# A mixture of experts and a top-half attention: the shared expert's units spread over all router batches, and the result rows put back inside the next batch

### What does this kernel compute?

```python
def experts(xt):                      # 4096 tokens, D = 256, I = 512, E = 8, two experts a token
    scores = softmax(xt @ gate_w.T)
    _, idx = top_k(scores + gate_b, 2)
    comb = (take(scores, idx)[..., None] * one_hot(idx, E)).sum(1)
    for e in range(E):
        h = swiglu((xt @ w1[e] + b1[e]) * (xt @ w3[e] + b3[e]))
        routed += comb[:, e, None] * (h @ w2[e] + b2[e])
    shared = swiglu((xt @ sw1 + sb1) * (xt @ sw3 + sb3)) @ sw2 + sb2
    return routed + shared

def select(x):                        # per sequence: 256 of 512 tokens, 16 heads of 16
    gate = sigmoid((x @ Wg)[..., 0])
    _, idx = top_k(gate, 256)
    a = x[idx]
    q, k, v = a @ Wq, a @ Wk, a @ Wv
    o = softmax(q @ k.T / 4) @ v @ Wo
    return zeros_like(x).at[idx].set(o * gate[idx])

x = x + experts(layernorm(x))
...
x = x + select(layernorm(x))
```

### What was edited?

In the experts stage the shared expert's 64 units are counted through. Each of the eight router batches now carries five of them (`FILL = (2, 2, 1)`: two ahead of the logits, two behind, one behind the turning of the weights), batch 0 all of its first four behind its logits; 24 units are left behind the routing. A batch's second matmul follows two units later, after the next batch's units 0 and 1. The 71 clears are dealt out: ten are issued before the loads of batch 2's rows, and ten or eleven after each further load.

In the select stage the first group's scores of batch `b` move to the end of the step before: the first half ahead of the output projection, the second behind it, with the turning of the next batch's rows between. Spreading back and adding the rows are cut in two halves and move into the next step, one half behind the first and one behind the second group of the next batch. The gate column gets a third buffer.

```diff
         SHARED_U = BATCH * NU
+        FILL = (2, 2, 1)
+        FILLED = sum(FILL)
...
             sp.wait_ge(zero_set, 1)
-            for n in range(NB):
-                sp.dma_start(xs_d[n * BLK:(n + 1) * BLK, 0:DEST], blank[:, :]).then_inc(zeroed, 16)
+
+            def clear_blocks(n0, n1):
+                for n in range(n0, n1):
+                    sp.dma_start(xs_d[n * BLK:(n + 1) * BLK, 0:DEST], blank[:, :]).then_inc(zeroed, 16)
+
+            share = NB // (BATCH - 1)
+            clear_blocks(0, share)
             sp.wait_ge(c_loaded, 16 * N_CONST)
             sp.dma_start(xs_d[:, DEST:DEST + 1].rearrange("(n p) c -> p n c", p=P), dest[:, 2 * NT:2 * NT + NB].bitcast(F32).unsqueeze(2),
                          allow_slow_non_contiguous=True).then_inc(zeroed, 16)
             for b in range(2, BATCH):
                 sp.wait_ge(acc0, b - 1)
                 sp.dma_start(xin[:, b % 2, :, :], tok(x_in, b)).then_inc(x_loaded[b % 2], 16)
+                clear_blocks((b - 1) * share, b * share if b < BATCH - 1 else NB)
 
             sp.wait_ge(eid_ready, 1)
...
 
-            def up(i, first, last):
-                if i == 0 and first == 0:
-                    pe.wait_ge(ws_loaded, 64)
-                if first == 0:
-                    pe.wait_ge(xT_ready, i + 1)
-                for n in range(first, last):
+            def units(first, last):
+                for u in range(first, last):
+                    i, n = u // NU, u % NU
                     c, part = n // 2, n % 2
-                    u = i * NU + n
+                    if u == 0:
+                        pe.wait_ge(ws_loaded, 64)
+                    if n == 0:
+                        pe.wait_ge(xT_ready, i + 1)
+                    if n == 2 and i:
+                        down(i - 1)
                     if u >= 2:
                         pe.wait_ge(prod_ready, u - 1)
                     for w, bank in ((w1[SH], 2 * (n % 2)), (w3[SH], 2 * (n % 2) + 1)):
...
             for b in range(BATCH):
+                u = b * FILLED
                 hidden(b)
-                if b >= LAG:
-                    up(b - LAG, 0, 3)
-                logits(b)
-                if b >= LAG:
-                    up(b - LAG, 3, 6)
+                if b == 0:
+                    logits(b)
+                    units(u, u + FILL[0] + FILL[1])
+                else:
+                    units(u, u + FILL[0])
+                    logits(b)
+                    units(u + FILL[0], u + FILL[0] + FILL[1])
                 turn(b)
-                if b >= LAG:
-                    up(b - LAG, 6, NU)
+                units(u + FILL[0] + FILL[1], u + FILLED)
                 bias2(b)
-                if b >= LAG:
-                    down(b - LAG)
             pe.wait_ge(both_ready, 1)
             pe.wait_ge(acc0, BATCH)
             for x in range(2):
                 m = pe.matmul(ps[:, 6 + x, 0:E * NT], lower[:, x, :], both[:, :, :], start=True, stop=True)
             m.then_inc(prefix_p, 1)
-            for i in range(BATCH - LAG, BATCH):
-                up(i, 0, NU)
-                down(i)
+            units(BATCH * FILLED, SHARED_U)
+            down(BATCH - 1)
 
             pe.wait_ge(pos_ready, 1)
 
...
 
-            def up(i, first, last):
-                if i == 0 and first == 0:
-                    dve.wait_ge(ws_loaded, 64)
-                if first == 0:
-                    link2.start(i)
-                for n in range(first, last):
-                    unit(i * NU + n, n, i * HT + n // 2, ps[:, 2 * (n % 2) + 1, :], b13[SH], hid[:, i % 2, n // 2, :], SEQ)
-                if last == NU:
-                    link2.end()
+            def units(first, last):
+                for u in range(first, last):
+                    i, n = u // NU, u % NU
+                    if u == 0:
+                        dve.wait_ge(ws_loaded, 64)
+                    if n == 0:
+                        link2.start(i)
+                    unit(u, n, i * HT + n // 2, ps[:, 2 * (n % 2) + 1, :], b13[SH], hid[:, i % 2, n // 2, :], SEQ)
+                    if n == NU - 1:
+                        link2.end()
...
             def down(i):
...
             for b in range(BATCH):
-                if b >= LAG:
-                    up(b - LAG, 0, 3)
+                u = b * FILLED
+                if b:
+                    units(u, u + FILL[0])
                 shift(b)
-                if b >= LAG:
-                    up(b - LAG, 3, 5)
+                if b:
+                    units(u + FILL[0], u + FILL[0] + 1)
                 route(b)
                 if b + 1 < BATCH:
                     norm(b + 1)
-                if b >= LAG:
-                    up(b - LAG, 5, NU)
+                units(u + (FILL[0] + 1 if b else 0), u + FILLED)
                 begin(b)
-                if b >= LAG:
-                    dve.wait_ge(acc0, b - LAG + 1)
-                    down(b - LAG)
 
             place_ = Chain(dve, s3, 14)
...
-                up(i, 0, NU)
-                down(i)
+            units(BATCH * FILLED, SHARED_U)
+            down(BATCH - 1)
...
 
-            def scores(a, n):
-                if n == 0:
+            def score_half(a, n, half):
+                for j in range(ST_):
+                    for i in (2 * half, 2 * half + 1):
+                        m = pe.matmul(ps[:, i, j * SEL:(j + 1) * SEL], qT[rows(i), a % 2, n, j * P:(j + 1) * P], kT[rows(i), a % 2, n, :],
+                                      start=True, stop=True, skip_group_check=True)
+                m.then_inc(s["sp"], 1)
+
+            def first_scores(a, half):
+                if half == 0:
                     pe.wait_ge(s["kT"], 2 * a + 2)
                     if a:
                         pe.wait_ge(s["on"], a)
-                        pe.wait_ge(s["oT"], a)
-                        pe.wait_ge(s["o2"], a)
+                elif a:
+                    pe.wait_ge(s["oT"], a)
+                    pe.wait_ge(s["o2"], a)
+                score_half(a, 0, half)
+
+            def scores(a, n):
                 for half in (0, 1):
-                    if n:
-                        pe.wait_ge(s["ex"], a * PAIRS + 2 * n - 1 + half)
-                    for j in range(ST_):
-                        for i in (2 * half, 2 * half + 1):
-                            m = pe.matmul(ps[:, i, j * SEL:(j + 1) * SEL], qT[rows(i), a % 2, n, j * P:(j + 1) * P], kT[rows(i), a % 2, n, :],
-                                          start=True, stop=True, skip_group_check=True)
-                    m.then_inc(s["sp"], 1)
+                    pe.wait_ge(s["ex"], a * PAIRS + 2 * n - 1 + half)
+                    score_half(a, n, half)
...
 
-            def spread_back(a):
+            def spread_back(a, part):
                 pe.wait_ge(s["o2"], a + 1)
-                for t in range(TT):
+                if part and spread_bank(a, 0) == spread_bank(a, 1):
+                    pe.wait_ge(s["outd"], a + 1)
+                for t in (2 * part, 2 * part + 1):
                     for j in range(ST_):
-                        m = pe.matmul(ps[:, 4 + t // 2, t % 2 * DIM:(t % 2 + 1) * DIM], pselT[:, a % 2, j, t * P:(t + 1) * P], o2[:, j, :],
+                        m = pe.matmul(ps[:, spread_bank(a, part), t % 2 * DIM:(t % 2 + 1) * DIM], pselT[:, a % 2, j, t * P:(t + 1) * P], o2[:, j, :],
                                       start=(j == 0), stop=(j == ST_ - 1))
                 m.then_inc(s["outp"], 1)
 
             for a, b in steps:
-                if a is not None:
-                    scores(a, 0)
-                if b is not None:
+                if a is None:
                     turn_h(b)
-                if a is not None:
+                else:
+                    if a:
+                        spread_back(a - 1, 0)
                     max_rows(a, 0)
                 if b is not None:
                     gate(b)
@@ -2317,7 +2333,10 @@
                 if b is not None:
                     gate_column(b)
                 if a is not None:
-                    scores(a, 1), max_rows(a, 1), scores_turned(a, 1), values(a, 0), scores(a, 2)
+                    scores(a, 1)
+                    if a:
+                        spread_back(a - 1, 1)
+                    max_rows(a, 1), scores_turned(a, 1), values(a, 0), scores(a, 2)
                 if b is not None:
                     select(b), turn_select(b, 0)
                 if a is not None:
@@ -2339,7 +2358,16 @@
                 if b is not None:
                     project_v(b)
                 if a is not None:
-                    turn_out(a), project_out(a), spread_back(a)
+                    turn_out(a)
+                if b is not None:
+                    first_scores(b, 0)
+                if a is not None:
+                    project_out(a)
+                if b is not None:
+                    if b + 1 < BATCH:
+                        turn_h(b + 1)
+                    first_scores(b, 1)
```

(77 more changed lines are left out.)

### Where does the old version spend its time?

The page is one execution under the profiler, slowest core; times in us unless marked ns, Lnnn a source line. Parts: engine busy times, 40 slices in busy tenths (PEclk is TensorE's granted clock), DMA queues, the critical chain, the costliest instruction groups (busy, mean ns, idle before and its releaser), DMA issues. The chain is left out here.

```text
span 3485.6 us, 47976 instructions
## 1 busy us (share of the span) xinstructions
PE 2991.6 (86%) x17674; PEld 2232.9 (64%) x17674; DVE 2349.6 (67%) x5745; ACT 1279.4 (37%) x2513; POOL 186.8 (5%) x181
## 2 busy tenths in 40 slices
PE   4999954888999999995488999999899989478887
PEld 2656542544599999993257676776767678355554
DVE  6877723455477777777578887888888784354552
ACT  2343311222244444442254535445453542133332
POOL 0000000003411010110000000000000000000000
PEclk8999976999999999997699999999999997699988
DMA  2000045002299999996201111111111100100000
GB/s 68 13 25 19 7 120 67 13 6 100 94 320 315 326 317 323 318 317 216 90 26 38 37 62 47 41 37 38 40 51 46 47 20 1 64 13 25 13 19 13
DMA packets 203644, 326.80 MB, mean 94 GB/s; under 512 B 37449, under 2 KB 157522, under 8 KB 202258
## 3 DMA queue, kind: packets, MB, share of 16 engines
q1 hardware_dynamic: 196930, 305.97, 26.6%
q0 software_dynamic: 6480, 17.77, 1.3%
HBM read 275.18 MB, written 48.50 MB: 93 GB/s over the span
## 5 line engine op out<-in xcount | busy, mean ns | idle before, releaser
L767 PE MATMUL ex_ps<-ex_xbT,ex_w 128*128 128x128 f32 x4544 | 530.3, 275 | 0.5 <-issue 0.5
L767 PEld LDWEIGHTS ex_ps<-ex_xbT,ex_w 128*128 128x128 f32 x4544 | 524.0, 192 | 4.3 <-issue 0.7
L1389 PE MATMUL de_ps<-de_hT,de_w 128*128 128x512 f32 x640 | 311.4, 631 | 24.1 <-DMA de_w<-in_w_kqv_dram 19.1
L896 ACT ACTIVATE ex_t<-ex_ps,ex_b 128x128 f32<-128x128 f32 x568 | 208.8, 368 | 334.2 <-PE ex_ps L767 316.4
L711 PE MATMUL ex_ps<-ex_xT,ex_w 128*128 128x512 f32 x512 | 230.5, 607 | 12.5 <-DVE ex_gl L1008 9.1
L1389 PEld LDWEIGHTS de_ps<-de_hT,de_w 128*128 128x128 f32 x640 | 123.5, 203 | 152.4 <-issue 144.5
L1008 DVE SCALAR_TENSOR_TENSOR ex_gl<-ex_ps,ex_b,ex_t 128x128 f32<-128x128 f32 (+1 forms) x316 | 123.7, 392 | 136.6 <-ACT ex_t L896 67.2
L711 PEld LDWEIGHTS ex_ps<-ex_xT,ex_w 128*128 128x128 f32 x512 | 98.0, 195 | 131.9 <-issue 115.0
L1008 DVE SCALAR_TENSOR_TENSOR ex_gm<-ex_ps,ex_b,ex_t 128x128 f32<-128x128 f32 (+1 forms) x316 | 122.0, 386 | 47.9 <-ACT ex_t L869 46.6
L1864 DVE SCALAR_TENSOR_TENSOR de_ya<-de_kx,de_taps,de_ya 128x512 f32<-128x512 f32 x192 | 142.9, 750 | 15.2 <-ACT de_ya L1657 10.7
L177 PE MATMUL mx_ps<-mx_hT,mx_w_in 128*128 128x512 f32 x320 | 142.3, 600 | 8.3 <-ACT mx_hT L249 8.3
(11 more groups left out here) (386 smaller groups left out, 5740.7 us busy)
## 6 DMA issues: line engine op xcount, KB each, us to landing
ex_w<-in_w_all_dram SPq DMA_DIRECT2D x144, 1024.0 KB, 6.2
ex_w<-in_w_all_dram SPq DMA_DIRECT2D x72, 512.0 KB, 8.6
de_w<-in_w_kqv_dram SPq DMA_DIRECT2D x80, 256.0 KB, 3.1
de_ab<-alpha_d SPq DMA_DIRECT2D x8, 2048.0 KB, 7.1
ex_xb<-ex_xs_d SPq DMA_DIRECT2D x71, 129.0 KB
ex_xs_d<-ex_blank SPq DMA_DIRECT2D x71, 128.5 KB, 8.1
ex_w<-ex_y_d SPq DMA_DIRECT2D x16, 512.0 KB, 6.1
mx_xin<-in_x_dram SPq DMA_DIRECT2D x8, 512.0 KB, 3.9
```

Of the source, the lines that this page charges most:

```text
L767: m = pe.matmul(ps[:, n % 4, x * BLK:(x + 1) * BLK], w[:, k, part * HID + c * P:part * HID + (c + 1) * P], xbT[sx][:, k, :], start=(k == 0 ...
L896: act.activation(t1[:, n % 2, 0:BLK], ps[:, n % 4, 0:BLK], ACT.Identity, bias=b13[s][:, 0, n:n + 1]).then_inc(t1_ready, 1)
L1389: m = pe.matmul(ps[:, n % 2, :], w[:, g % SLOTS, k, n % 2 * P:(n % 2 + 1) * P], hT[:, k, :], start=(k == 0), stop=(k == KT - 1))
```

### How long did it take before?

| what | value |
|---|---|
| time, median of 3 | 3486.49 us (3484.98 to 3487.21) |
| the profiled execution | 3487.34 us, span 3485.6 us |
| PE busy | 2991.6 us (86%) |
| DVE busy | 2349.6 us (67%) |
| ACT busy | 1279.4 us (37%) |
| shared expert's first matmuls, L711, 512 instructions | 230.5 us busy |
| clears of the scratch tensor, 71 transfers of 128.5 KB | median 8.1 us from issue to landing |

### Faster or slower?

New time over old: 0.9737, so faster.

The changed kernel takes 3391.2 us in the median (3380.77 to 3404.15, four runs), beside 3485.73 us for the kernel before (3475.45 to 3487.21). The ratio is 0.9737, with a 95% interval of 0.9698 to 0.9776: faster by 94.5 us, where 50 us had been forecast.

What follows compares the result with a forecast made beforehand. The prediction took the experts and select stages to follow each other without overlap, so that savings in each come off the end: 3486.5 - 23 (experts) - 27 (select) = 3436 us, between 3412 and 3464 us.

Steps and rivals of the forecast that it cites:

- Routing, forecast 32 us earlier: Experts stage: five fill units make a batch 35 us instead of 48.5 us, so routing ends at 790 us, 32 us earlier.
- an estimated 10 us for shared weights and a low clock at the start: Experts stage: 10 us added to eight batches of 35 us from 500 us, giving an end at 790 us.
- the transfer as the bound of the first batches: Start of routing: batch 2's rows queue behind all 71 clears, and VectorE waits 29.17 us for them.
- The moved second matmul, forecast to give back 9 us: Experts stage: one second matmul moves behind routing, giving back about 9 us of 32 us, so 23 us are saved.
- the forecast's own mark: Experts stage: the end of routing, put near 822 us before the change and at 790 us after it.
- The select stage, forecast 27 us from a shorter chain: Select stage: next batch's maxima start some 4.5 us earlier; 3.9 us net over seven hand-overs saves 27 us.
- The way to a slower time, each batch still at 48.5 us: Experts stage: latency binds batches, routing ends 66 us later, select returns 27, kernel about 3525 us; slower given 0.05.

### Why the direction was right and the size was not

The forecast was 3436 us, 50 us faster, with a range of 3412 to 3464 us; measured were 3391.2 us. Two steps failed: a second matmul that was priced as a cost behind the routing, where that stretch became shorter, and TensorE's clock in the select stage, which had no term. In the profiled executions, 106.6 us apart, the routing up to the last accumulator start gave 6.5 us more than forecast, the stretch behind it 23.8 us more, the select stage 21.3 us more, and 5.0 us came from elsewhere.

**What made the kernel faster.** Four gains, two in each stage. The largest is that an idle stretch at the start of the routing is gone. Before the change VectorE stood 29.17 us there for the rows of batch 2, which queued behind 71 clears, while TensorE had no units of the shared expert yet. The change cures it twice. With the clears all up front again the kernel took 3393.7 us, with the units back in batches 3 to 7 it took 3397.2 us, and with both undone 3435.9 us: the cure is worth 39 to 42 us, and the second cure adds nothing that the times can show. In the kernel with both undone the wait was 34.6 us, 5.4 us longer than before the change, so in the kernel before the cure was worth rather less. Second, in the select stage, some 31 us come from the shorter chain between steps. Third, there, some 17 us come from TensorE's clock. Fourth, 8 to 14 us come from the deferred second matmul of the shared expert. The four make 95 to 104 us, the profiled executions differ by 106.6 us, the medians by 94.5 us.

**Routing, forecast 32 us earlier: right in its mechanism, a little short.** The forecast had five fill units a batch take 35 us where eight took 48.5 us. Measured: 34.7 us. The last accumulator start came 38.5 us earlier in the profile. The forecast also set aside an estimated 10 us for shared weights and a low clock at the start; no run shows such a term, as the first batch took 31.1 us and the later ones 30.4 to 39.2 us. It named the transfer as the bound of the first batches, which holds for the kernel before, and met it with both parts of the change together. Either is enough: with the early units in place, clears up front cost 2.5 us in the median, within that run's interval.

**The moved second matmul, forecast to give back 9 us: this step failed.** It was counted as work that moves behind the routing. What counted was the wait. Behind the routing, three second matmuls at the ends of their batches stood about 3.5 us each for the last hidden rows, and VectorE stood 64.9 us in all for the eight results; two units later, TensorE has other matmuls to run while the rows are made, and VectorE waits once, for 8.8 us. From the last accumulator start to the first routed block it took 120.1 us instead of 134.9 us, with 24 units and four second matmuls in both. By the forecast's own mark, which lay behind the last batch's second matmul, it took 118.7 us instead of 125.9 us, with one second matmul more. About 6 us of the gain are clock: TensorE was busy 114.5 us instead of 120.3 us, at a granted clock of 0.97 instead of 0.94. With the units in batches 3 to 7 the kernel took 3410.9 us with the second matmul at its batch's end and 3397.2 us with it two units later; in their traces this stretch took 135.9 and 121.8 us, the routing ended 5.8 us earlier with the second matmul at the batch's end, and the first routed block started 8.3 us later. With the early units and the second matmul directly behind the eighth unit it took 3430.2 us: there it stands inside the router's chain, and the early units need the deferral.

**The select stage, forecast 27 us from a shorter chain: right for the chain, but the clock was put at nothing, and this step failed.** The stage shrank from 468.0 us to 419.7 us, 48.3 us. In the kernel before, TensorE's clock fell to its half level, 1.2 GHz, for part of every step and came back to 2.4 GHz: the granted clock was 0.58 from 3216 to 3220 us, 0.50 from 3228 to 3232 us and 1.00 from 3236 us on, and the four matmuls of the gate, at 3216 us, took 3.17 us where they take 1.88 us now. The forecast read its chain from rows at full clock, a projection of 1.99 us and a spread of 3.72 us, and had no term for what the rest of the step could gain. In the changed kernel's profile the steady steps have a granted clock of 1.00, and the stage's 2528 matmul instructions are busy 353.1 us instead of 369.0 us. The cause was tried by itself: 128 instructions of filler in TensorE's waits, in the kernel before and with its chain whole, took the stage from 468.0 to 450.6 us and the kernel from 3492.6 to 3470.6 us. What is left between 450.6 and 419.7 us, 31 us, is the chain, near the 27 us forecast; it was not run by itself. The traces bear it out: from the start of the output projection to the next batch's first turning of row maxima each of the seven hand-overs took 10.42 us before and 5.7 us after, 33 us in all, and a steady step fell from 54.6 to 47.6 us.

Before the clock fell in these steps TensorE was not idle for long: no wait for row maxima lasted over 2.9 us. The Trainium skill, TensorE: Matmul & The Clock Gate, in its section "A second HAM failure mode: psum-queue depth-cycling", tells of a kernel in which TensorE idled briefly between groups of matmuls so often that its clock swung between the two levels. The traces agree so far: the wait for row maxima fell from 47.6 us in 25 waits to 14.8 us with the filler and 17.3 us with the change, and in both the stage's clock rose from 0.87 to 0.94. Yet the select stage of the changed kernel does not always keep the full clock: in the kernel with the units in batches 3 to 7 and the second matmul at its batch's end, which shares that stage, the wait was 16.3 us, the clock fell to 0.50 around 3078 us and again around 3130 us, and the stage took 426.4 us at 0.91. Why it fell there stays open.

**The way to a slower time, each batch still at 48.5 us: it did not come.** A batch was bound by its units, not by the router's latency: three fewer took it to 34.7 us, and with the units moved back to batches 3 to 7 a batch without any took 17.4 us.

**What stays open.** Some 5 us of the profiled difference lie in stages that the change does not touch. The runs of the changed kernel spread from 3380.8 to 3404.2 us, and the slower one was, the lower was its granted clock, from 0.931 down to 0.923. The select stage, the same in the changed kernel and in its five variants, took 416 to 421 us in five of the six traces and 426.4 us in the one named above. The first routed block starts at 891.7 us in the changed kernel's trace, at 901.4 us with the clears up front and at 909.5 us with the units moved back, where the medians differ by only 2.5 and 6.0 us, so terms below some 18 us in the routing are not settled. Part of what the cure is worth beyond the wait itself may also be clock: from 500 to 580 us it was granted at 0.50 before the change and at 0.76 to 0.91 after it. This was not tried.

### What carries over to other kernels?

When a consumer needs the last product of a chain on another engine, try issuing it a unit or two later: what this can save is not its own duration but the wait ahead of it, and that wait stands in the table of waits. Before adding up what several parts of a change save, ask which of them remove the same idle stretch; undo them one at a time and together. Where a stage swings between TensorE's two clock levels, price its matmuls at both, since taking out waits can also give back the clock.

### What was not expected of the hardware?

Work whose result nobody reads made a kernel faster: 128 added matmul instructions, 32.5 us of TensorE's time, lie in waits, and the kernel takes 22 us less at a ratio of 0.9931. And TensorE's clock fell to half in every steady step of the select stage before, although no wait for row maxima in that stage lasted over 2.9 us.
